# A cyclic step order for a four-layer sequence kernel, its quantiser across the loop seam, and the windowed attention's key rows in one VectorE step

### Which function is being tuned?

```python
# X: (8, 512, 128) f32, 16 heads of 8
x = layernorm(x + linear_attn(x))      # cumulative K V^T per head, Y @ B^T, @ Wc.T
x = layernorm(x + fp4_ffn(x))          # gate, up, down (352 wide); inputs and weights quantised in blocks of 16
x = layernorm(x + window_attn(x))      # rotary q and k, window of 64, softmax, @ w_proj.T
x = layernorm(x + ternary_ffn(x))      # silu(w1 x)*(w2 x); gelu(h1 .); gelu(h2 .); w3
```

### Which lines change?

The list ORDER gets a batch shift for each step, in place of one shift for each letter, so that the loop's seam can lie anywhere in the cycle. It now lies between the first and the second part of the quantiser's second half; the first part of the first half stands behind `c_hidden 1, 2, 0`, where it was behind `c_gate 1`. `a_norm`, `a_normed` and `a_quant` now stand ahead of `b_score 0`, `a_down` directly behind `a_turnh 1`, the next batch's `a_turn` behind that, and `d_normed` (GpSimd alone) behind `c_hidden 1, 1, 1`. In the window attention, k is transposed once in place of twice, and VectorE writes all four head groups of kx_w in one operation; it wrote two, and ScalarE the other two from the second copy.

```diff
-            ("d_hidden", 2, 2, 1), ("b_turnqk",), ("a_scores", 0), ("a_scores", 1), ("b_max", 0), ...
-            ("a_state", 1), ("b_max", 3), ("a_values",), ("d_out", 1), ("b_split",), ("d_norm",), ("a_y", 0), ("b_turnm",),
-            ("a_y", 1), ("b_score", 0), ("a_norm",), ("d_normed",), ("a_normed",), ("a_quant",), ("b_score", 1), ("b_weigh", 0),
...
-            ("a_up", 2), ("c_gate", 0), ("a_gate", 3), ("a_up", 3), ("c_gate", 1), ("a_quanth", 0, 0), ("c_gate", 2), ("c_gate", 3),
-            ("c_hidden", 1, 0, 0), ("c_hidden", 1, 0, 1), ("a_quanth", 0, 1), ("c_hidden", 1, 1, 0), ("c_hidden", 1, 1, 1),
-            ("c_hidden", 1, 2, 0), ("a_turnh", 0), ("a_quanth", 1, 0), ("c_hidden", 1, 2, 1), ("c_hidden", 1, 3, 0), ("c_hidden", 1, 3, 1),
-            ("a_quanth", 1, 1), ("c_hidden", 2, 0, 0), ("c_hidden", 2, 0, 1), ("a_turnh", 1), ("c_hidden", 2, 1, 0), ("a_down",),
-            ("c_hidden", 2, 1, 1), ("a_norm2",), ("a_normed2",),
+            (-1, "c_hidden", 2, 0, 0), (0, "a_quanth", 1, 1), (-1, "c_hidden", 2, 0, 1), (0, "a_turnh", 1), (0, "a_down"),
+            (1, "a_turn"), (-1, "c_hidden", 2, 1, 0), (1, "a_proj", 0), (-1, "c_hidden", 2, 1, 1),
+            (-1, "d_hidden", 2, 2, 0), (0, "b_turn"), (1, "a_proj", 1), (0, "a_norm2"), (0, "a_normed2"), (0, "b_proj"),
+            (-1, "d_hidden", 2, 2, 1), (0, "b_values"), (-1, "d_hidden", 2, 3, 0), (1, "a_scores", 0), (1, "a_scores", 1),
+            (0, "b_turnqk"), (1, "a_scores", 2), (1, "a_scores", 3), (0, "b_max", 0), (1, "a_state", 0),
...
+            (1, "a_values"), (-1, "d_out", 1), (0, "b_max", 3), (0, "b_split"), (-1, "d_norm"), (1, "a_y", 0),
+            (1, "a_y", 1), (0, "b_turnm"), (1, "a_norm"), (1, "a_normed"), (1, "a_quant"), (0, "b_score", 0),
+            (0, "b_score", 1), (0, "b_weigh", 0), (0, "b_score", 2), (0, "b_weigh", 1), (0, "b_out", 0), (1, "a_turnq"),
...
+            (1, "a_up", 2), (0, "c_gate", 0), (1, "a_gate", 3), (1, "a_up", 3), (0, "c_gate", 1), (0, "c_gate", 2),
+            (0, "c_gate", 3), (0, "c_hidden", 1, 0, 0), (0, "c_hidden", 1, 0, 1), (0, "c_hidden", 1, 1, 0),
+            (0, "c_hidden", 1, 1, 1), (-1, "d_normed"), (0, "c_hidden", 1, 2, 0), (1, "a_quanth", 0, 0),
+            (0, "c_hidden", 1, 2, 1), (1, "a_quanth", 0, 1), (0, "c_hidden", 1, 3, 0), (0, "c_hidden", 1, 3, 1),
+            (1, "a_turnh", 0), (1, "a_quanth", 1, 0),
...
-        BATCH = {"a": 1, "b": 0, "c": 0, "d": -1}
+        A_STEPS = [step[1:] for step in sorted(ORDER, key=lambda step: -step[0]) if step[1][0] == "a"]
+        def body(steps, i):
+            for shift, name, *which in ORDER:
+                idx = i + shift
+                if name in steps and not (isinstance(idx, int) and (idx >= B or idx < (name[0] == "a"))):
+                    steps[name](idx, *which)
 # ScalarE
-                act.wait_ge(p["qkT"], 3 * i + 3)
-                for m in range(M // 2, M):
-                    act.activation(kx_w[:, :, m, :], by_chunk(bank[TURNQK_BANK[2]]), ACT.Copy,
-                                   scale=const("row_head")[:, m:m + 1]).then_inc(a["kxw"], 1)
 # VectorE
-                dve.tensor_tensor(kx_w[:, :, 0:M // 2, :], by_chunk(bank[TURNQK_BANK[1]]).unsqueeze(2).to_broadcast([P, NC, M // 2, C]),
+                dve.tensor_tensor(kx_w[:, :, :, :], by_chunk(bank[TURNQK_BANK[1]]).unsqueeze(2).to_broadcast([P, NC, M, C]),
 # TensorE
-                for n, src in enumerate((q_w, k_w, k_w)):
+                for n, src in enumerate((q_w, k_w)):
...
-                    pe.wait_ge(a["kxw"], 2 * i + 2)
```

More of the change, by code:

```diff
@@ L223, in build @@
             "xTa", "qxa", "kxa", "kva", "ya", "xqT", "silu", "hqT",
-            "xTw", "vxa", "vxw", "qTw", "kxw", "maxT", "exp", "xTf", "silu_f", "gelu1", "gelu2", "hi")}
+            "xTw", "vxa", "vxw", "qTw", "maxT", "exp", "xTf", "silu_f", "gelu1", "gelu2", "hi")}
         v = {n: sem("v_" + n) for n in (
@@ L277, in build @@
         TURNQ_BANK, GATE_BANK, UP_BANK, TURNH_BANK, DOWN_BANK = A0, A0, A1, (A0, A1, A1, A0), A1
-        TURNW_BANK, QK_BANK, VW_BANK, TURNQK_BANK, TURNM_BANK, SUM_BANK = Q0, (Q1, Q2), Q3, (Q0, Q1, Q2), Q0, (A1, C1)
+        TURNW_BANK, QK_BANK, VW_BANK, TURNQK_BANK, TURNM_BANK, SUM_BANK = Q0, (Q1, Q2), Q3, (Q0, Q1), Q0, (A1, C1)
         TURNF_BANK, FFN_BANK, HIDDEN_BANK, OUT_BANK = C1, (C0, C1), (C0, C1), C0
@@ L289, in build @@
         ORDER = [
-            ("a_turn",), ("a_proj", 0), ("d_hidden", 2, 2, 0), ("b_turn",), ("a_proj", 1), ("b_proj",), ("b_values",),
-            ("d_hidden", 2, 2, 1), ("b_turnqk",), ("a_scores", 0), ("a_scores", 1), ("b_max", 0), ("d_hidden", 2, 3, 0),
-            ("a_scores", 2), ("a_scores", 3), ("b_max", 1), ("d_hidden", 2, 3, 1), ("a_state", 0), ("b_max", 2), ("d_out", 0),
-            ("a_state", 1), ("b_max", 3), ("a_values",), ("d_out", 1), ("b_split",), ("d_norm",), ("a_y", 0), ("b_turnm",),
@@ L294, in build @@
-            ("a_y", 1), ("b_score", 0), ("a_norm",), ("d_normed",), ("a_normed",), ("a_quant",), ("b_score", 1), ("b_weigh", 0),
-            ("b_score", 2), ("b_weigh", 1), ("b_out", 0), ("a_turnq",), ("b_norm", 0), ("b_weigh", 2), ("b_normed", 0), ("b_out", 1),
-            ("a_gate", 0), ("b_norm", 1), ("a_up", 0), ("a_gate", 1), ("a_up", 1), ("b_normed", 1), ("a_gate", 2), ("c_turn",),
-            ("a_up", 2), ("c_gate", 0), ("a_gate", 3), ("a_up", 3), ("c_gate", 1), ("a_quanth", 0, 0), ("c_gate", 2), ("c_gate", 3),
@@ new lines, in build @@
+            (1, "a_turn"), (-1, "c_hidden", 2, 1, 0), (1, "a_proj", 0), (-1, "c_hidden", 2, 1, 1),
+            (-1, "d_hidden", 2, 2, 0), (0, "b_turn"), (1, "a_proj", 1), (0, "a_norm2"), (0, "a_normed2"), (0, "b_proj"),
+            (-1, "d_hidden", 2, 2, 1), (0, "b_values"), (-1, "d_hidden", 2, 3, 0), (1, "a_scores", 0), (1, "a_scores", 1),
+            (0, "b_turnqk"), (1, "a_scores", 2), (1, "a_scores", 3), (0, "b_max", 0), (1, "a_state", 0),
+            (-1, "d_hidden", 2, 3, 1), (0, "b_max", 1), (1, "a_state", 1), (-1, "d_out", 0), (0, "b_max", 2),
@@ new lines, in build @@
+            (1, "a_values"), (-1, "d_out", 1), (0, "b_max", 3), (0, "b_split"), (-1, "d_norm"), (1, "a_y", 0),
+            (1, "a_y", 1), (0, "b_turnm"), (1, "a_norm"), (1, "a_normed"), (1, "a_quant"), (0, "b_score", 0),
+            (0, "b_score", 1), (0, "b_weigh", 0), (0, "b_score", 2), (0, "b_weigh", 1), (0, "b_out", 0), (1, "a_turnq"),
+            (0, "b_norm", 0), (0, "b_weigh", 2), (0, "b_normed", 0), (0, "b_out", 1), (1, "a_gate", 0), (1, "a_up", 0),
+            (0, "b_norm", 1), (1, "a_gate", 1), (0, "b_normed", 1), (1, "a_up", 1), (0, "c_turn"), (1, "a_gate", 2),
@@ L315, in by_head @@
             return ps[:, :, 0:M * BLOCKS * C].rearrange("p r (m k n) -> p r m k n", m=M, k=BLOCKS)
-        BATCH = {"a": 1, "b": 0, "c": 0, "d": -1}
[L319 to L322, removed]
+        A_STEPS = [step[1:] for step in sorted(ORDER, key=lambda step: -step[0]) if step[1][0] == "a"]
[4 more added lines that the diff above has]
+                    steps[name](idx, *which)
         def all_bodies(eng, steps):
-            body(steps, 0, "abc")
+            body(steps, 0)
             with eng.Fori(1, B - 1) as i:
                 body(steps, i)
-            body(steps, B - 1, "bcd")
-            body(steps, B, "d")
+            body(steps, B - 1)
+            body(steps, B)
         def first_half(steps, j, late):
-            at = ORDER.index(("a_quant",)) + 1
-            for name, *which in ORDER[at:] if late else ORDER[:at]:
-                if name in steps and name[0] == "a":
+            at = A_STEPS.index(("a_quant",)) + 1
+            for name, *which in A_STEPS[at:] if late else A_STEPS[:at]:
+                if name in steps:
                     steps[name](j, *which)
@@ L501, in b_turnqk @@
             def b_turnqk(i):
-                act.wait_ge(p["qkT"], 3 * i + 1)
+                act.wait_ge(p["qkT"], 2 * i + 1)
                 act.activation(qT_w[:, :], bank[TURNQK_BANK[0]][:, :], ACT.Copy).then_inc(a["qTw"], 1)
-                act.wait_ge(p["qkT"], 3 * i + 3)
-                for m in range(M // 2, M):
-                    act.activation(kx_w[:, :, m, :], by_chunk(bank[TURNQK_BANK[2]]), ACT.Copy,
-                                   scale=const("row_head")[:, m:m + 1]).then_inc(a["kxw"], 1)
             def b_split(i):
@@ L733, in b_turnqk @@
             def b_turnqk(i):
-                dve.wait_ge(p["qkT"], 3 * i + 2)
-                dve.tensor_tensor(kx_w[:, :, 0:M // 2, :], by_chunk(bank[TURNQK_BANK[1]]).unsqueeze(2).to_broadcast([P, NC, M // 2, C]),
-                                  const("row_head")[:, 0:M // 2].unsqueeze(1).unsqueeze(3).to_broadcast([P, NC, M // 2, C]),
+                dve.wait_ge(p["qkT"], 2 * i + 2)
+                dve.tensor_tensor(kx_w[:, :, :, :], by_chunk(bank[TURNQK_BANK[1]]).unsqueeze(2).to_broadcast([P, NC, M, C]),
+                                  const("row_head").unsqueeze(1).unsqueeze(3).to_broadcast([P, NC, M, C]),
```

### What does the profiler show before the change?

The page is one execution under the profiler, slowest core; times in us unless marked ns, Lnnn a source line. Parts: engine busy times, 40 slices in busy tenths (PEclk is TensorE's granted clock), DMA queues, the critical chain, the costliest instruction groups (busy, mean ns, idle before and its releaser), DMA issues.

```text
span 974.5 us, 28616 instructions
## 1 busy us (share of the span) xinstructions
PE 750.7 (77%) x12835; PEld 584.8 (60%) x12835; DVE 527.2 (54%) x1049; ACT 347.4 (36%) x561; POOL 108.5 (11%) x138
## 2 busy tenths in 40 slices
PE   2655577799868986698868987699868896697686
PEld 1542456487746776476746775477746676475565
DVE  4263574565467365565468365565558365565330
ACT  1311234245324433245324533245324533243241
POOL 1000000020111101020111101020101102020112
PEclk9765678889988999889978998999978998899888
DMA  6000000000000000000000000000000000000000
GB/s 197 2 12 1 1 3 14 1 1 2 4 24 0 4 3 25 1 1 3 4 24 0 3 3 25 1 1 3 5 23 0 3 3 14 0 1 2 13 0 11
DMA packets 13496, 10.64 MB, mean 11 GB/s; under 512 B 752, under 2 KB 12096, under 8 KB 13376
## 3 DMA queue, kind: packets, MB, share of 16 engines
q1 hardware_dynamic: 13376, 8.74, 3.0%
HBM read 6.64 MB, written 2.10 MB: 9 GB/s over the span
## 4 chain that ended last, share of the span: by engine, by line
PE 55%; DVE 24%; issue 11%; ACT 5%; POOL 4%; SPq 1%; DMA 0%; POOLq 0%; DVEq 0%; ACTq 0%
PE bank L1126 6%; PE bank L1122 6%; PE bank L1123 5%; PE bank L893 3%; PE bank L1134 3%; PE bank L933 3%; DVE rope_c L754 3%; PE quad L993 3%; PE bank L1073 3%; PE bank L952 2%; PE bank L934 2%; DVE x L656 2%; POOL ln_rs L398 2%; PE quad L834 2%; PE bank L1103 2%
## 5 line engine op out<-in xcount | busy, mean ns | idle before, releaser
L1122 PE MATMUL bank<-hid_f,hh_T 128*128 128x512 f32 x256 | 111.8, 437 | 0.0
L1126 PE MATMUL bank<-hid_f,hh_T 128*128 128x512 f32 x256 | 105.9, 414 | 3.0 <-POOL hid_f L403 3.0
L1123 PE MATMUL bank<-hid_f,hh_T 128*128 128x512 f32 x256 | 105.5, 412 | 0.0
L396 POOL TENSOR_TENSOR ln_ve<-ln_mv,eps 128x4 f32<-128x4 f32 (+1 forms) x40 | 8.0, 199 | 603.4 <-DVE ln_mv L647 603.4
L403 POOL TENSOR_TENSOR hid_f<-shared,hid_f 128x512 fp32r<-128x512 f32 x32 | 43.2, 1349 | 223.9 <-ACT hid_f L528 223.9
L741 DVE TENSOR_REDUCE max_w<-quad 128x16 f32<-128x1536 f32 x32 | 56.1, 1753 | 18.1 <-PE quad L1006 18.1
L1126 PEld LDWEIGHTS bank<-hid_f,hh_T 128*128 128x128 f32 x256 | 51.5, 201 | 18.3 <-POOL hid_f L403 6.4
L1122 PEld LDWEIGHTS bank<-hid_f,hh_T 128*128 128x128 f32 x256 | 52.1, 203 | 12.3 <-ACT shared L532 0.2
L483 ACT ACTIVATE shared_w<-bank 128x352 f32<-128x352 f32 x32 | 14.9, 464 | 122.7 <-PE bank L934 122.7
L1123 PEld LDWEIGHTS bank<-hid_f,hh_T 128*128 128x128 f32 x256 | 52.1, 204 | 10.2
L1103 PE MATMUL bank<-xT_f,w_T 128*128 128x512 f32 x64 | 34.2, 534 | 29.1 <-DVE shared L772 22.4
(11 more groups left out here) (202 smaller groups left out, 1780.1 us busy)
## 6 DMA issues: line engine op xcount, KB each, us to landing
x_in<-in_L_attn_X_dram SPq DMA_DIRECT2D x8, 256.0 KB, 3.0
hh_nat<-in_L_ffn_h_w_dram SPq DMA_DIRECT2D x2, 1024.0 KB
out_dram<-x_out SPq DMA_DIRECT2D x8, 256.0 KB, 2.4
shared_w<-in_L_ffn_w_w_dram SPq DMA_DIRECT2D x2, 256.0 KB
cst<-in_consts_dram SPq DMA_DIRECT2D x1, 436.0 KB, 3.4
x<-in_L_ffn_w_w_dram SPq DMA_DIRECT2D x1, 256.0 KB
yT_w<-in_L_attn_w_attn_dram SPq DMA_DIRECT2D x1, 192.0 KB, 2.9
shared_w<-in_L_ffn_w_down_dram SPq DMA_DIRECT2D x1, 176.0 KB, 3.0
```

Source lines behind the costliest of these rows:

```text
L1122: pe.matmul(ps, w[:, 0, k, :], x[:, 0, k, :], start=(k == 0), stop=False)
L1123: pe.matmul(ps, w[:, 1, k, :], x[:, 0, k, :], start=False, stop=False)
L1126: last = pe.matmul(ps, w[:, 0, k, :], x[:, 1, k, :], start=False, stop=(k == NK - 1))
```

### How fast was the old version?

| | before |
|---|---|
| median of 3 runs | 982.1 us |
| profiled execution, its own time / its span | 976.31 us / 974.5 us |
| mean granted TensorE clock | 0.88 |
| TensorE matmul busy | 750.7 us (77%) |
| VectorE busy | 527.2 us (54%) |
| ScalarE busy | 347.4 us (36%) |
| GpSimd busy | 108.5 us (11%) |
| chain that ended last | TensorE 55%, VectorE 24%, issue 11%, ScalarE 5%, GpSimd 4% |

### Did it help?

The edit saved 5.5% of the run time.

| | before | after |
|---|---|---|
| median | 981.91 us (4 runs) | 928.18 us (4 runs) |
| ratio, with its 95% interval | | 0.945 (0.9355 to 0.9545) |
| profiled execution, its own time / its span | 976.31 / 974.5 us | 922.52 / 920.7 us |
| mean granted TensorE clock | 0.880 | 0.908 |
| TensorE matmul busy | 750.7 us | 724.4 us |

The kernel became 5.5% faster, 54 us, where 22 us were forecast and 940 us was the lower end of the range. Of the span's 53.8 us, half is less time in which no matmul ran (27.5 us), and half is less matmul time (26.3 us). About 4 us of the latter are eight times the 0.5 us of the transposes that were dropped; the rest is the same work in less time, at a higher mean granted clock.

A forecast was written before the change was run, and what follows sets the result against it. The prediction took TensorE's queue and three VectorE chains it waits for as the bound. Gains of 2.0, 0.5 and 0.5 us made 3.0 us a period, about 22 us in all: 982 to 960 us, 8 times in 10 between 940 and 979.

The forecast's parts named there:

- three VectorE chains: TensorE's predicted waits each period: quantising x1, the last gate's low part, and the hidden rows' quantiser ahead of its second-half transposes.
- the first layer's norm, moved ahead of a group of attention scores: Ahead of the quantised input's transposes: chain starts about 1.6 us earlier, most of a 2.35 us wait goes, 2.0 us a period.
- moving the hidden rows' quantiser out of the last feed-forward's gates: At the last gate: removes a 3.22 us wait and perhaps 2.5 us of slow matmuls, nearly all returned; 0.5 us gain.
- GpSimd working in the same stretch: Behind the last gate: 3 to 4 us added to about 14 us of undisturbed VectorE quantiser work.
- the seam as a cost of 1 us on VectorE: In the hidden rows' quantiser behind the last gate: 1 us added for the loop's seam.
- The dropped transposes: In the window attention: four of twelve transposes go, a third of 1.53 us, 0.5 us a period.
- The factor of seven and a half periods: Over the whole run: 3.0 us a period, times some seven and a half periods, gives about 22 us.
- The way to the other side: Quantiser ends 3 us or more late, TensorE idles, clock falls: about 993 us; slower by over 1% had 0.10.

### Why the kernel got faster, and where the prediction went wrong

The main cause is the order of a few steps around the gates of the FP4 feed-forward: three pairs of neighbouring steps are swapped there. Put into the kernel before by themselves, the swaps took it to 941.7 us against 979.0, ratio 0.9615; taken out of the changed kernel, they left 967.0 us against 979.0, ratio 0.9875. Before, VectorE's product for the first gate was queued behind the layer norm of the window attention's second half, whose input TensorE makes later. The next gate needs that product, so TensorE waited 1.73 us for it in each of the six inner periods. One gate later it waited 1.11 us more, because the product came late through ScalarE and VectorE and TensorE had nothing else to do. With the product first, the step from the first gate to the second fell from 4.85 to 2.94 us; with the last feed-forward's transposes ahead of the third gate, the 1.11 us became a wait of 1.5 to 1.9 us for these transposes, with the gate right behind them. How the gain divides among the three swaps was not tried.

What such waits cost is more than their length. With the gate order alone the mean period of 109.2 us lost 1.9 us of idle time and 2.9 us of clock loss (the length of each stretch times one minus its granted clock; the granted clock is one of two levels, and the same pair of 128x352 matmuls took 1.38 us where it was 0.50 and 0.76 us where it was 1.00). In the changed kernel with the gate order undone, the span without matmul time is only 6.8 us longer (203.1 against 196.3), but the matmuls take 38.7 us more (763.1 against 724.4). The Trainium skill, "TensorE: Matmul & The Clock Gate", section "Part 1: The HAM clock gate", says that the array has an idle state at 1.2 GHz and a busy one at 2.4, set by its recent activity; the trace agrees, 1.38 against 0.76 us for the same pair. Why one order loses the clock in one stretch and another order in the next was not settled: with the first layer's norm ahead of the attention scores alone, the clock from that norm to the quantised input's transposes fell to 0.81, where before it stood at 0.98.

The second cause is the place of the loop's seam, where each engine jumps back to the start of the loop's body. With the cyclic order kept and the seam back behind the FP4 layer's down product the kernel took 940.1 us, ratio 0.9612 against 0.945. TensorE stands for 3.14 us at the new seam, but it would wait there for the quantiser in any case: 4.37 us with the seam elsewhere, and 4.54 us in the changed kernel itself where the loop has ended.

Point by point:

- The prediction named three VectorE chains as the waits of a period: the quantiser of the FP4 layer's input, the low part of the last feed-forward's last gate, and the quantiser of the hidden rows. This step failed. The list was short of a fourth, the product between the FP4 layer's gates, although the kernel before waited 23.3 us there over the run, the most of all waits of TensorE. The swapped gate steps were in the change's list and got no term in the sum, and they are 37 of the 54 us.
- It gave the first layer's norm, moved ahead of a group of attention scores, a gain of 2.0 us a period. The 2.35 us ahead of the quantised input's transposes went, but alone, with GpSimd's part of the last norm moved too, this made the kernel 0.7% slower (985.6 us against 977.2): two score groups stood next to each other and TensorE waited 1.88 us for ScalarE between them, the gates kept their waits, and the period's clock loss rose from 9.1 to 12.3 us. A chain that started earlier was worth nothing while the next waits stood.
- It said that moving the hidden rows' quantiser out of the last feed-forward's gates would remove a 3.22 us wait and the slow matmuls behind it, and be nearly all given back ahead of the transposes of the quantiser's second half, for 0.5 us a period. That held: alone it took 972.5 us against 977.2, a mean period of 108.7 us against 109.2, with a new wait of 3.44 us there.
- Within it, 3 to 4 us were added for GpSimd working in the same stretch. The ten operations of both halves add up to 12.6 us undisturbed, 15.0 us a batch in the kernel before and 16.2 after the change. So the 3.6 us of stretching were there as forecast, but 2.4 us of them had been there before: the change added 1.2.
- It took the seam as a cost of 1 us on VectorE. What the seam does on TensorE was not looked at, and its place is worth 1.7%.
- The dropped transposes were put at 0.5 us a period, and took 1.04 in place of 1.53 us. But with the key rows as before, the changed kernel took 922.8 us, ratio 0.9438 against 0.945, so no gain of the whole can be measured.
- The factor of seven and a half periods was right: 7.3 us a period made 54 us.
- The way to the other side was a quantiser that ends 3 us late, with TensorE idle ahead of its transposes and the clock falling there, for 993 us. TensorE does stand idle there, 3.14 us at the seam and 0.17 to 0.64 us for the quantiser in five periods, and the clock of that stretch fell from 1.00 to 0.84 in the mean. But the three stretches from the last feed-forward's hidden products to the down product grew by only 2.5 us, and the stretch of its gates ahead of them shrank by 3.2, so the kernel did not get slower by it.

One by one, the parts come to 3.9% for the gate order, 1.7% for the seam, 0.8% for the quantiser, 0.7% lost by the norm and nothing for the key rows. Their sum is near the 5.5% measured, though only the gate order was tried both ways, put into the kernel before and taken out of the changed one. The other steps that changed places (the norm behind the down product, the maxima and states of the two attentions) were not tried apart.

### What carries over to other kernels?

In a reordered pipeline, take the list of waits of the busiest engine first and check every reordered pair of steps against it; here a short operation that stood in its engine's queue behind one with a later input passed that wait on to the busiest engine. Count a wait of TensorE with the slower matmuls around it, by the granted clock of the stretch. Try a loop's seam where the engine would wait anyway.

### What did the runs show of the hardware?

Some operations of VectorE took longer while GpSimd worked on SBUF. Two rows of VectorE and the row of GpSimd that each overlaps, from the changed kernel's timelines:

```profile
493.33 1.61 DVE L594 TENSOR_SCALAR hh_nat<-hh_nat 128x704 int32<-128x704 int32 x1
...
501.16 1.21 DVE L590 TENSOR_SCALAR q_sc<-q_amax 128x44 f32<-128x44 f32 x1
```

```profile
493.27 1.29 POOL L408 TENSOR_TENSOR hid_f<-shared,hid_f 128x512 fp32r<-128x512 f32 x1 [16.54 <-ACT hid_f L529]
...
501.06 2.48 POOL L408 TENSOR_TENSOR hid_f<-shared,hid_f 128x512 fp32r<-128x512 f32 x2
```

The same two operations took 0.53 and 0.19 us before, in a stretch where GpSimd did nothing: an operation on 44 numbers a lane took six times as long when it met the other engine. Not every operation was stretched: the quantiser's reciprocal, at 502.40 us beside the same GpSimd row, took its usual 0.43 us, and its reduction at 500.24, beside another GpSimd operation, its usual 0.89. The Trainium skill, "SBUF — State Buffer", section "SBUF: two separate sides", says that the pair of ports which the two engines share is held for a whole instruction and the loser blocks; the first row, which ends 0.38 us after GpSimd's, agrees.

A loop's seam showed as a gap of TensorE of 0.7 to 1.6 us where matmuls had run without a gap right ahead of it (one pass showed none), and of 2.8 to 3.3 us where it stood behind six transposes that had waited 0.45 us for a semaphore. Why the second is longer was not tried.
